# GpSimd waits for the products once per two pairs of gathers instead of once per pair

### What is the reference?

```python
h_s = s @ lin1_ws * a * _inv(S_IN)
h_v = jnp.einsum('nci,cd->ndi', v, lin1_wv) * a[:, :, None] * _inv(V_IN)
hid = jax.nn.silu(edge_scalars @ fc_w1 * _inv(R))
w = hid @ fc_w2 * _inv(FC_HID)
w1, w2, w3, w4, w5 = jnp.split(w, [64, 128, 160, 192], axis=-1)
es = h_s[edge_src]
ev = h_v[edge_src]
...
m_s1 = w1 * es * e0
m_s2 = w4 * jnp.einsum('eci,ei->ec', ev, e1) * _inv(3)
m_v1 = (w2 * es)[:, :, None] * e1[:, None, :]
m_v2 = w3[:, :, None] * ev * e0[:, :, None]
m_v3 = w5[:, :, None] * jnp.cross(ev, e1[:, None, :]) * _inv(2)
...
agg_s = jax.ops.segment_sum(mid_s, edge_dst, num_segments=n) * inv_nn
agg_v = jax.ops.segment_sum(mid_v, edge_dst, num_segments=n) * inv_nn
```

### Which lines change?

The wait before the gathers of group q stood ahead of each pair and asked for the products of the group four before it. Now it stands only ahead of the pairs with even q, and asks for the products of the group three before it, which are those that the pair behind it (odd q) needs. The wait is a `wait_ge` and an increment of a semaphore. Both edge stages use this function.

```diff
             def body(i, par):
                 hold(pool, e.index[par], 8 * i + 16 - 8 * par)
                 for q in range(Q):
-                    hold(pool, e.prod, i * Q + q - Q + 1)
+                    if q % 2 == 0:
+                        hold(pool, e.prod, i * Q + q - Q + 2)
                     for h in range(2):
                         pool.indirect_dma_start(
                             out=rows[:, q, h], out_offset=None, in_=h_dram[l],
```

### Where does the old version spend its time?

How to read it: one execution, slowest core, us unless ns; L and a number is a source line. 1 busy time by engine, 2 the same in 40 slices (tenths; PEclk the granted TensorE clock), 3 DMA queues, 4 the chain that set the end, 5 groups by cost and what they waited for, 6 DMA issues and landing times.

```text
span 2178.4 us, 45894 instructions
## 1 busy us (share of the span) xinstructions
PE 1912.3 (88%) x11139; PEld 1168.5 (54%) x11139; DVE 1335.5 (61%) x4417; ACT 505.5 (23%) x1333; POOL 1539.6 (71%) x1649
## 2 busy tenths in 40 slices
PE   8889889889989888988867989989989899889987
PEld 5345445445445444544564556656556566556555
DVE  4666666666666666666735555656555655555655
ACT  5211211211211212121252222222222222222222
POOL 1777777777777777777307777777777777777775
PEclk9989989988998999999888898999898989898988
DMA  5333333333333333333212222222222222222223
GB/s 167 91 95 90 96 90 96 90 94 90 87 91 94 91 95 91 95 91 90 70 54 66 71 69 72 70 71 70 71 70 70 71 69 71 70 71 70 70 71 83
DMA packets 141054, 179.46 MB, mean 82 GB/s; under 512 B 59893, under 2 KB 98965, under 8 KB 140698
## 3 DMA queue, kind: packets, MB, share of 16 engines
q0 software_dynamic: 77568, 132.49, 24.8%
q1 hardware_dynamic: 63098, 42.47, 7.3%
q10 hardware_dynamic: 288, 3.21, 0.4%
HBM read 171.77 MB, written 6.14 MB: 82 GB/s over the span
## 4 chain that ended last, share of the span: by engine, by line
PE 26%; issue 21%; DMA 17%; DVE 15%; POOL 15%; DVEq 3%; SPq 1%; ACT 1%; POOLq 0%; ACTq 0%
POOL rows L514 15%; DMA rows<-h_rows,idx 14%; DVE prod L834 7%; PE ps L596 4%; PE ps L590 4%; PE ps L605 3%; DMA edge_in<-in_edge 3%; DVE prod L830 3%; PE ps L586 3%; PE ps L572 3%; PE ps L574 2%; DVEq L843 2%; PE ps L741 1%; PE ps L731 1%; PE ps L727 1%
## 5 line engine op out<-in xcount | busy, mean ns | idle before, releaser
L514 POOL DMA_INDIRECT rows<-h_rows,idx x1616 | 1533.4, 949 | 622.4 <-issue 415.9
L830 DVE TENSOR_TENSOR prod<-ps,rows 128x256 f32<-128x256 f32 x808 | 339.5, 420 | 407.8 <-DMA rows<-h_rows,idx 194.5
L834 DVE TENSOR_TENSOR prod<-ps,rows 128x288 f32<-128x288 f32 (+1 forms) x1616 | 574.3, 396 | 0.0
L528 ACT ACTIVATE hidden<-ps 128x128 f32<-128x128 f32 (+1 forms) x808 | 244.8, 329 | 1408.9 <-PE ps L572 535.2
L605 PE MATMUL ps<-sel,part 128*128 128x96 f32 (+2 forms) x2828 | 406.3, 275 | 69.5 <-DVE acc L847 46.9
L605 PEld LDWEIGHTS ps<-sel,part 128*128 128x128 f32 (+2 forms) x2828 | 352.5, 183 | 186.2 <-DVE acc L847 67.4
L590 PE MATMUL ps<-weights,hidden 128*128 128x192 f32 x1616 | 413.5, 384 | 32.8 <-DVE prod L834 29.6
L596 PE MATMUL ps<-prod,whot 128*32 128x416 f32 (+1 forms) x3232 | 377.6, 543 | 1.1 <-issue 1.1
L590 PEld LDWEIGHTS ps<-weights,hidden 128*128 128x128 f32 x1616 | 284.7, 210 | 172.2 <-ACT hidden L528 86.9
L847 DVE TENSOR_TENSOR acc<-acc,ps 128x256 f32 (+1 forms) x404 | 155.5, 385 | 266.2 <-issue 225.1
L586 PE MATMUL ps<-weights,hidden 64*128 64x224 f32 x1616 | 279.3, 423 | 15.3 <-DVE prod L834 14.3
(11 more groups left out here) (135 smaller groups left out, 883.5 us busy)
## 6 DMA issues: line engine op xcount, KB each, us to landing
edge_in<-in_edge SPq DMA_DIRECT2D x101, 256.0 KB
rows<-h_rows,idx POOLq DMA_INDIRECT x1616
edge_in<-in_edge SPq DMA_DIRECT2D x202, 20.0 KB
h_rows<-h_out SPq DMA_DIRECT2D x10, 400.0 KB, 3.0
idx<-in_src SPq DMA_DIRECT2D x202, 4.0 KB
x_rows<-in_x_rows SPq DMA_DIRECT2D x5, 400.0 KB, 4.0
attr<-in_attr ACTq DMA_DIRECT2D x1, 1616.0 KB, 10.3
out<-acc SPq DMA_DIRECT2D x4, 400.0 KB, 4.3
```

The costliest lines, as they stand in the source:

```text
L514: pool.indirect_dma_start(out=rows[:, q, h], out_offset=None, in_=h_dram[l], in_offset=bass.IndirectOffsetOnAxis(ap=idx[:, par, 2 * q + h: ...
L528: act.activation(hidden[:, q * wide:(q + 1) * wide], hid_ps[:, q * wide:(q + 1) * wide], ACT.Silu, scale=scale).then_inc(e.hidden, 1)
L830: dve.tensor_tensor(prod[:, q, :, 0:2 * S].rearrange("p h (k c) -> p h k c", k=2), w[:, :, 0:2 * S].rearrange("p h (k c) -> p h k c", k=2) ...
L834: ins_ = dve.tensor_tensor(prod[:, q, h, 2 * S:layer.pn].rearrange("p (k i c) -> p k i c", k=layer.k, i=3), spread(w[:, h, 2 * S:layer.wn] ...
```

### What were the times without the change?

| what | before |
|---|---|
| median of 3 runs | 2186.46 us (2184.81 to 2186.95) |
| the profiled execution's own time | 2180.19 us |
| its span | 2178.4 us |
| busy: TensorE matmul / VectorE / ScalarE / GpSimd | 1912.3 / 1335.5 / 505.5 / 1539.6 us |
| gathers (L514) | 1616, mean 949 ns, 1533.4 us busy |
| GpSimd idle just before the gathers | 622.4 us |
| ... of it, until the first layer's and second layer's inputs are there | 42.2 us (indices) and 84.3 us (rows of h stored) |
| VectorE idle before L830, ended by a gather that landed | 194.5 us |
| mean granted clock of TensorE | 0.903 |

### What happened to the run time?

Run time went up by 2.5%.

The changed kernel takes 2242.74 us, the median of four runs (2236.31 to 2250.04), against 2186.68 us (2184.81 to 2186.95) for the kernel before: ratio 1.0247, 95% interval 1.0227 to 1.0267. It is slower by 56 us. The profiled execution took 2238.88 us with a span of 2237.1 us, 58.7 us more than before.

What follows compares the result with a forecast made beforehand. GpSimd was taken to set the pace: 1616 gathers times 1.25 us, 2020 of the 2178 us span. Removed waits counted nothing and new stops 11 us over the kernel before, giving 2197 us, range 2184 to 2222.

Steps and rivals of the forecast that it cites:

- The removed waits were given no worth: GpSimd in both edge stages: taking 404 waits away gains nothing, as idle is 0.30 us with or without a wait.
- The lag of the products reaches the new limit, so the kernel gets slower: Even pairs' waits: products come too late for the limit of 7.5 instead of 10 us; slower held at 0.60.
- two samples: Gathers at 614.85 us (products end 0.09 us ahead) and 1615.00 us, second layer (products too late by 0.02 us).
- The gather at 1615.00 us in the second layer: Second-layer sample: the products it would then need end at 1615.02 us, too late by 0.02 us.
- One late wait in fifteen at 0.4 us, 27 x 0.4 = 11 us: Of the 404 stricter waits of GpSimd, one in fifteen stops it for 0.4 us, 11 us in all.
- The first example of the prediction (0.09 us ahead): Gather at 614.85 us, first of group 226: products of group 223 ended at 614.76 us, 0.09 us ahead.
- A stall lets the others catch up, so not every late product costs: GpSimd's stricter waits: it can't make up its loss, but the others catch up during a stall; no separate size.

### Why was the prediction off in size?

**Main cause.** The forecast was 2197 us, at most 2222 us, by a sum of 11 us of new stops; the kernel took 2242.74 us, 56 us more than before. The change makes the wait of every pair of gathers with even q stricter: it asks for the products of three groups before instead of four. GpSimd paces both edge stages, with 1616 gathers at 0.95 us and 0.30 us between them, so what it waits is lost. In the trace after, 53 gathers stand behind more than 0.36 us of idle time, 57.5 us beyond the usual 0.30 (before: 4 gathers, 4.5 us), and the time rose by 56 us. With the waits of the odd pairs put back and only the stricter ones kept, the kernel was as slow, 1.0249 times the kernel before against 1.0247. With the same number of equally strict waits put ahead of the odd pairs instead, it lost 29 us.

**The removed waits were given no worth.** Right, as far as the runs can tell: putting back the waits that the change took out moved the ratio from 1.0247 to 1.0249. (The prediction counted 404 waits taken out and 404 made stricter. There are 400 of each, as the first groups of a layer have no wait; that changes nothing.)

**The lag of the products reaches the new limit, so the kernel gets slower.** Right; this is the mechanism, and slower was held the likeliest, at 0.60. But it rested on two samples, and one was misread. The gather at 1615.00 us in the second layer, said to come 0.02 us too early, is the second gather of a pair with odd q, and no wait of the change stands there. The pair that needs the products that end at 1615.02 us opens with the next gather, in the kernel before:

```profile
1616.26 0.95 POOL L514 DMA_INDIRECT rows<-h_rows,idx  x1 [0.30 <-DVE prod L834]
```

It comes 1.24 us after their end, which is in time.

**One late wait in fifteen at 0.4 us, 27 x 0.4 = 11 us.** This is the term that failed, in its count and in its price. In the kernel after, 39 waits held GpSimd, by 43.2 / 39 = 1.1 us each. Two things were wrong in it.

The first is the sample. Laid on the whole trace before, the prediction's own limit (the products end before the gather is due to start) is broken by 53 of the 400 even pairs, short by 41 us in sum. That is one in eight at 0.8 us, not one in fifteen at 0.4 us. Also, late products were taken as rare accidents, and 23 of the 39 holds are regular. In the first layer, some iterations have the sums of a finished node in TensorE and a scaling and a clearing in VectorE between the products of q = 0 and q = 1. In the kernel before, the products of q = 1 in all 23 such iterations end only after the next iteration's first gather has started, by 0.07 to 3.2 us. With the old waits put back behind these 23 iterations alone, the kernel took 2213.62 us instead of 2242.74 us.

The second is the limit. The prediction took a 7.5 us lag as still in time, and found products that ended 0.09 us ahead of their gather within it. But every first gather that was held in the kernel after started 0.79 to 0.81 us after the end of the products. So a product must end 0.8 us before the gather is due, not 0.0, and one that ends just as the gather is due costs 0.8 us. The trace before could have told: one of its own two true waits at the old limit ends in these rows (timeline of the kernel before).

```profile
508.20 0.81 DVE L834 TENSOR_TENSOR prod<-ps,rows 128x288 f32<-128x288 f32 x2
...
509.89 0.95 POOL L514 DMA_INDIRECT rows<-h_rows,idx  x1 [1.87 <-DVE prod L834]
```

The products end at 509.01 us and the gather starts at 509.89 us, 0.88 us later. The limit of 0.8 us is broken by 89 of the 400 even pairs of the trace before, short by 95 us in sum. The first example of the prediction (0.09 us ahead) was such a breach.

**A stall lets the others catch up, so not every late product costs.** Right, and stronger than expected: of 95 us of shortfall 43.2 us were paid, and with the strict wait at every pair instead of every second the kernel took 1.0254 times the kernel before, no more than the change.

**What was not in the sum.** 14 gathers in places without any wait had longer gaps, 14.3 us against 1.4 us before. They are described in the last section; they came with the strict wait too, since they stayed with the odd pairs' waits put back (13.5 us) and all but went with the strict wait at the odd pairs (0.8 us). By the gaps, the loss of 53 us is then 40 us at the changed wait and 13 us there. These gaps, more than the holds, make the odd pairs the better place for the strict wait: GpSimd's idle time was 658.2 us there instead of 678.0 us, and 13.5 us of the difference are these gaps, 6.2 us the holds (37.0 instead of 43.2 us).

**The clock as a rival.** TensorE's mean granted clock fell from 0.903 to 0.883 with the change, and its matmuls were busy for 1956.2 us instead of 1912.3. But the clock does not follow the time: in their profiled executions the kernel with the strict wait at the odd pairs took 2216.53 us at 0.881, and the one with a strict wait at every pair 2241.20 us at 0.886. At that same 0.886 a run of the kernel before took 2185.88 us, 55 us less. (The 0.903 of the kernel before is also the highest clock of all runs; seven further runs of the kernel before had 0.886 to 0.902.) GpSimd's idle time accounts for the span in each of them within 3.1 us. Whether the lower clock made some products later, and so has a part in the single holds, these runs do not separate.

The Trainium skill, page "Perfetto Trace Analysis", section "DMA Instruction — SWDGE (GPSIMD)", says that such an instruction's end in the profile is the end of writing descriptors, not the landing of the data. The trace agrees: where VectorE waited for a gather in the kernel before, its product started at least 1.6 us after the end of the second gather of the pair. These 1.6 us are a part of the lag of the products behind the start of their group's gathers, which is near the limit in the kernel before: 5.7 to 6.6 us on average in the first layer, and 8.4 us for q = 1 in node iterations, against a new limit of 7.5 - 0.8 = 6.7 us and an old one of 9.2 us.

### What carries over to other kernels?

Merging two waits of the engine that sets the pace into one "for the later of the two" saves nothing where the wait was already met, and takes one buffer of lead from the earlier of the two. Before doing so, list the slack at each such wait over the whole trace, by position in the iteration, and compare it with the time that a waiting engine needs to start after the event (0.8 us here), not with zero. If it must be merged, try each position in the iteration, and keep the old waits where irregular work makes the products late: here the old waits behind the nodes took back 29 of 56 us, and the other position 27 us, more through the gaps of the next section than through shorter stops at the wait.

### What did the runs show of the hardware that was not expected?

**A gather that is held starts 0.8 us after the event.** In the kernel after it was 0.79 to 0.81 us for all 39, whatever the length of the hold. It was the same in the other four kernels, but for six gathers with 0.88 or 0.89 us in the one with the odd waits put back, and the two of the kernel before. A gather that is not held has 0.30 us of idle ahead of it, with or without a wait in the program there, so the rest of the 0.8 us is hidden when the event is early enough. The Trainium skill, page "Perfetto Trace Analysis", same section, has the gather decoded and pushed into a wait queue ahead of the wait and passed on to the cores behind it; which of these steps the 0.5 us are is not shown here.

**Where the pair's wait is strict, every 108th gather starts 3.88 us or more after the event.** The 114th gather of each layer, and every 108th from there, is the second of an even pair. In the kernel after, the kernel with the odd waits put back and the kernel with the strict wait at every pair it started 3.87 to 3.89 us after the end of the products that its pair had waited for, in 41 of 42 cases (3.97 in the other), although no wait stands before it. In the kernel after, a pair whose first gather was held (0.79 us after the products):

```profile
611.68 0.81 DVE L835 TENSOR_TENSOR prod<-ps,rows 128x288 f32<-128x288 f32 x2
...
613.28 0.95 POOL L515 DMA_INDIRECT rows<-h_rows,idx  x1 [1.25 <-DVE prod L835]
...
616.37 0.94 POOL L515 DMA_INDIRECT rows<-h_rows,idx  x1 [2.14 <-issue]
...
617.62 0.95 POOL L515 DMA_INDIRECT rows<-h_rows,idx  x1 [0.30 <-issue]
```

The products end at 612.49 us, and 612.49 + 3.88 = 616.37 us. So something of 3.1 us lies between the wait and this gather beyond the 0.8 us, hidden when the products are 2.6 us or more ahead of the pair. In the kernel before, 12 of the 14 show nothing, since their products were 3.3 us or more ahead; the other two had 1.8 and 2.1 us and started 3.88 and 3.87 us after the products. In the kernel with the strict wait at the odd pairs the two gaps that were left, 0.25 and 0.59 us beyond 0.30, stand in the pair behind a held one, 4.79 and 5.14 us after the products which that one waited for; so 3.88 us from the last wait's event does not describe them. What it is, the trace does not name, and no run here tells.
